# Row-gated scaling over 16,384 rows: the last block stored row by row, its last row in two transfers of 120 and 8 partitions

## What was changed

The loads, the arithmetic and the first 63 stores stay. The store of block 63 is replaced: after both gains, ScalarE waits for the first row (j = 0) alone and stores it, 128 partitions x 16 KB; after the second row it stores that in two transfers, partitions 0 to 119 and partitions 120 to 127. The final wait on that buffer counts two more transfers.

```diff
+    LAST_CUT = P - P // PIECES
...
-            def rows(b, first, s):
+            def gains(first, s):
                 for j in range(R):
                     act.wait_ge(dot_done, first + j + 1)
                     add_one(s * R + j)
+
+            def rows(b, first, s):
+                gains(first, s)
                 act.wait_ge(scaled, first + R)
                 store(b, s)
+
+
+            def last_rows(b, first, s):
+                gains(first, s)
+                for j in range(R):
+                    c = slice(j * D, (j + 1) * D)
+                    act.wait_ge(scaled, first + j + 1)
+                    for q in ([slice(0, P)] if j < R - 1 else [slice(0, LAST_CUT), slice(LAST_CUT, P)]):
+                        act.dma_start(out_blocks[b][q, c], x[s][q, c]).then_inc(x_stored[s], 16)
...
-            for s in range(TAIL):
+            for s in range(TAIL - 1):
                 rows(ROUNDS * SLOTS + s, (ROUNDS * SLOTS + s) * R, s)
+            last_rows(BLOCKS - 1, (BLOCKS - 1) * R, TAIL - 1)
             for s in range(TAIL, SLOTS):
                 act.wait_ge(x_stored[s], ROUNDS * 16)
-            for s in range(TAIL):
+            for s in range(TAIL - 1):
                 act.wait_ge(x_stored[s], (ROUNDS + 1) * 16)
+            act.wait_ge(x_stored[TAIL - 1], (ROUNDS + R + 1) * 16)
```

## The computation

```python
xa = X @ alphas
val = X * xa[:, None]
return val + bias + X
```

## Baseline

| | us |
|---|---|
| median of three runs (lowest to highest) | 1247.68 (1247.35 to 1247.8) |
| profiled execution, its own time | 1247.65 |
| span of the profiled execution | 1245.8 |
| VectorE busy in the span | 1136.3 (91%) |
| ScalarE busy | 27.2 (2%) |
| a 4 MB load, median from issue to landing | 25.1 |
| a 4 MB store, median from issue to landing | 53.6 |

### Profiler output for the unedited kernel

The page is one execution under the profiler, slowest core; times in us unless marked ns, Lnnn a source line. Parts: engine busy times, 40 slices in busy tenths (PEclk is TensorE's granted clock), DMA queues, the critical chain, the costliest instruction groups (busy, mean ns, idle before and its releaser), DMA issues.

```text
span 1245.8 us, 1279 instructions
## 1 busy us (share of the span) xinstructions
DVE 1136.3 (91%) x384; ACT 27.2 (2%) x129; POOL 8.6 (1%) x6
## 2 busy tenths in 40 slices
DVE  5999999999998898988989989889898898988983
ACT  0000000000000000000000000000000000000000
POOL 2000000000000000000000000000000000000000
DMA  9999999999999999999999999999999999999998
GB/s 403 423 437 436 424 436 438 432 428 436 437 430 431 436 436 430 432 435 437 428 433 436 436 425 436 438 432 428 436 436 431 431 435 437 430 432 435 436 429 385
DMA packets 18514, 536.93 MB, mean 431 GB/s; under 512 B 2096, under 2 KB 2128, under 8 KB 2128
## 3 DMA queue, kind: packets, MB, share of 16 engines
q1 hardware_dynamic: 9216, 268.44, 50.0%
q10 hardware_dynamic: 9296, 268.47, 49.9%
HBM read 268.47 MB, written 268.44 MB: 431 GB/s over the span
## 4 chain that ended last, share of the span: by engine, by line
another core or an unknown queue 65%; DVE 15%; issue 10%; DMA 6%; SPq 1%; DVEq 0%; POOLq 0%; ACTq 0%
DVE products L93 9%; DVE x L100 6%; DMA out_y<-x 4%; DMA x<-in_r_X 2%; SPq L64 1%; DVEq L31 0%; POOLq L31 0%; SPq L71 0%; DVEq L91 0%; DVEq L119 0%; ACTq L133 0%; POOLq L82 0%; DVEq L114 0%; POOLq L166 0%
## 5 line engine op out<-in xcount | busy, mean ns | idle before, releaser
L93 DVE SCALAR_TENSOR_TENSOR products<-x,alphas_all 128x4096 f32<-128x4096 f32 x128 | 571.1, 4461 | 90.5 <-DMA x<-in_r_X 73.4
L100 DVE SCALAR_TENSOR_TENSOR x<-x,gain,bias_all 128x4096 f32<-128x4096 f32 x128 | 568.1, 4480 | 0.0
L130 ACT ACTIVATE gain<-dot 128x1 f32<-128x1 f32 x128 | 26.0, 203 | 1167.9 <-DVE products L93 1167.9
L93 DVE DVE_READ_ACCUMULATOR products<-x,alphas_all 128x1 f32 x128 | 18.0, 141 | 0.0
L82 POOL PARTITION_BROADCAST alphas_all<-x x1 | 4.3, 4292 | 10.0 <-DMA x<-in_alphas_bias 10.0
L84 POOL PARTITION_BROADCAST bias_all<-x x1 | 4.3, 4297 | 0.0
L130 ACT ACT_TABLE_LOAD x1 | 1.3, 1283 | 23.1 <-DVE products L93 23.1
L166 POOL MEMSET const-bfloat16-1.0<- 128x1 bf16 x1 | 0.1, 101 | 0.0
L166 POOL MEMSET const-uint8-127<- 128x1 uint8 x1 | 0.1, 101 | 0.0
L166 POOL MEMSET const-float32-0.0<- 128x1 f32 x1 | 0.1, 98 | 0.2 <-issue 0.2
L166 POOL MEMSET const-float32-1.0<- 128x1 f32 x1 | 0.1, 98 | 0.0
## 6 DMA issues: line engine op xcount, KB each, us to landing
x<-in_r_X SPq DMA_DIRECT2D x64, 4096.0 KB, 25.1
out_y<-x ACTq DMA_DIRECT2D x64, 4096.0 KB, 53.6
x<-in_alphas_bias ACTq DMA_DIRECT2D x1, 32.0 KB, 9.6
out_y<-in_r_X ACTq DMA_DIRECT2D x1, 1.0 KB, 11.3
```

The lines of the kernel that those rows point to most:

```text
L93: nc.vector.scalar_tensor_tensor(products[:], x[s][:, j * D:(j + 1) * D], 1.0, alphas_all[:], ALU.mult, ALU.mult, accum_out=dot[:, k:k + 1 ...
L100: nc.vector.scalar_tensor_tensor(row, row, gain[:, k:k + 1], bias_all[:], ALU.mult, ALU.add).then_inc(scaled, 1)
L130: nc.scalar.activation(gain[:, k:k + 1], dot[:, k:k + 1], ACT.Copy, bias=1.0).then_inc(gain_ready, 1)
```

## Timing with the edit

New time over old: 1.0025, so close to no change.

The change makes the kernel slower: 1250.79 us, median of nine runs (1249.72 to 1251.66), against 1247.65 us before (nine runs, 1247.15 to 1247.88). The ratio is 1.0025 with a 95% interval of 1.0017 to 1.0033. The profiled execution took 1250.29 us, its span is 1248.5 us against 1245.8.

The account below looks back on a forecast made before the run. The prediction took the kernel to be bound by its DMA engines, at the end too. Earlier issue counted nothing; the likelier sparing of the lagging engine took 0.5 us off 1247.7, giving 1247.2 us, range 1246.2 to 1248.5.

Parts of the forecast that it names:

- An earlier issue of the first half is worth nothing, as the engines have no idle time: Last store: its first half can be issued some 4.4 us before 1226.82, but busy engines make this worth nothing.
- 120 partitions go to 15 engines and the other 8 to eight: Second row's transfers: fifteen engines take eight packets each, sparing the sixteenth 4.9 us; eight engines gain 0.6 us each.
- One engine lags behind the others, and the change spares it eight packets: Kernel's end: one engine lags about 1.3 us; if spared, the end comes 0.6 to 1.2 us earlier, held somewhat likelier.
- every 16 KB packet was priced at 0.61 us: Last block's second row: eight packets of 16 KB were priced at 4.9 us, one more packet at 0.6 us.
- the laggard among the eight engines that get one packet more: Kernel's end: if the lagging engine is one of the eight given an extra packet, the end is 0.6 us later.
- The strongest way to slower: Second row: 120 partitions over only eight engines, the other eight on the same ones; end 3.6 us later, 1251.3; slower 0.07.

## Review

### Why the prediction was wrong

The prediction was 1247.2 us, no change, with a range to 1248.5; the kernel takes 1250.79 us, 0.25% more than the 1247.65 before.

**The main cause.** The cut of the second row makes packets longer, on the engine that ends last too. (A packet is what one partition sends in one transfer: 32 KB in the old store, 16 KB in the new ones.) With the last block stored row by row but its second row in one transfer of 128 partitions, the kernel took 1247.62 us, as before, and each of the 256 packets of 16 KB took 0.61 us. With the cut at 120 partitions 40 of them took longer, and two of these, 2.33 and 1.44 us, lie on the path of the engine that ends last.

**An earlier issue of the first half is worth nothing, as the engines have no idle time: right.** The first half of the last store was issued over 4 us earlier in the kernel with the second row uncut, and that kernel is within 0.1% of the old one.

**120 partitions go to 15 engines and the other 8 to eight: right.** The 4-byte packets, one for each engine's part as read above, rose by 23, which is 16 + 15 + 8 less the 16 of the old store. The kernel with the 120 partitions alone counts 15 more than before (2111 against 2096), and the change 8 more than that (2119).

**One engine lags behind the others, and the change spares it eight packets: half right.** In the kernel before one engine ends at 1244.85 us, alone for its last packet of 1.21 us. But it was not the spared one, if the engine that comes last out of block 62 is the same in both kernels: with the change, that engine has eight packets of the 120 partitions and one of the 8. It gained a packet in place of losing eight. The ends were also misread: a window enters a packet by its start. The lagging packet starts at 1243.64 and lasts to 1244.85, not 1243.75 (the windows show its 66 GB/s from 1243.5 to 1244, and 0 behind it); the other engines end from 1242.49 to 1243.40, not by 1242.5.

**The step that failed: every 16 KB packet was priced at 0.61 us.** The prediction weighed the case that came, the laggard among the eight engines that get one packet more, and priced it at 0.6 us. The path of the last engine gives the sum for the two profiled executions, whose last packets end at 1244.85 and 1247.64 us, 2.79 apart: the eight packets of the first row took 7.47 us in place of 4.89 (+2.59), the ninth packet of the second row 0.61, the packets at half the size 0.07 (16 of 0.611 against 8 of 1.213), and this engine had come to the last block 0.50 us earlier than in the execution before (1234.67 against 1235.17): 2.59 + 0.61 + 0.07 - 0.50 = 2.77. So the ninth packet cost its 0.6 us as priced, and 2.59 us came from packets of the row before it, which the prediction left at 0.61 us each. The medians differ by 3.1 us; the profiled execution, 1250.29 us, is below its median, and what the other executions lost more was not traced.

**Where the stretched packets come from.** The two long packets belong to the first row, whose transfer of 128 partitions was not touched and shows no long packet when the second row is uncut. The first of them began at 1238.37 us. By then 11 of the other 15 engines had finished that row (all 15 did so from 1237.62 to 1239.07) and stood in the second, dealt out in another way, while the laggard still had two packets of the first row to move. Just before, at 1238.24, one packet of the second row had begun that took 1.99 us; no other packet over 0.7 us began until 1239.10. The two other kernels with a transfer of 120 partitions show such a pair as well: with the second row sent elsewhere in HBM, 2.15 and 2.23 us from 1238.24 and 1238.33; with the 8 partitions left out, after one of 0.75 us, 1.86 and 2.14 us from 1238.27 and 1238.68. It looks as if an engine that runs ahead meets the one behind and slows it; that is read from the times, and no run shows the meeting itself.

What they might collide on was narrowed down. It isn't the number of transfers: two of 128 partitions took 1247.62 us, one of 128 and one of 120 took 1250.27. It isn't the ninth packet: with the cut at 112 and 16 partitions the path of the last engine has eight, and the kernel still took 1248.92 us (ratio 1.0014, 1.0002 to 1.0027), the last three packets of the laggard's first row lasting 1.57, 1.44 and 2.61 us in the profiled execution. It isn't the transfer of 8 partitions: without it the kernel took the 1250.27 us just given. The distance of 32 KB between the rows in HBM isn't it either: with the second row sent to rows 20 KB apart it took 1251.44 us, with 41 long packets in place of 40. What is left is not settled: the reading of SBUF, or a path between it and the engines, would fit these runs, but none of them shows it, and one other distance does not rule out HBM altogether. What the traces do show is that the loss goes with the division over the partitions: every traced kernel with a transfer of fewer partitions has packets of 16 KB over 0.7 us (17 to 60 of them), and the one row by row with 128 each has none (615 ns at most).

The estimate that most packets of the second row take 1.2 us asks for too much, though: with two halves of 64 partitions it gives 1252.5 us, and 1250.38 was measured. Eight transfers of 16 partitions took 1250.73. With the halves, the engine that ends last is, by its path, one that was not behind when the block began: seven of its eight packets of the second row are long. So which engines meet, at what, and how they share it stays open; no run here names them.

**The strongest way to slower** was priced at 1251.3 us, close to what came, but by a mechanism that did not happen: 120 partitions over eight engines, fifteen each. The transfer used 15. That the time was near was luck.

### What to carry to other kernels

Where the DMA engines are never idle (in the kernel here a share of 0.98 to 1.00 from 1210 to 1240 us), a transfer of all 128 partitions is worth keeping whole: here every cut of the second row by partitions (at 120, 112 or 64, or into eight of 16) lost 1.2 to 3.1 us by the medians, while a cut by columns, row by row, lost nothing. Count what each engine gets, but do not price a packet of one division at what it costs in another, above all while a transfer of the old division is still under way on the engine that lags. To see such a loss, divide the rate by the DMA share in the windows of the stretch: from 1238 to 1244 us it was 434 GB/s before and 326 after.

### What the runs showed that was not expected

- One engine arrives at the last block 1.4 to 1.5 us behind the next-to-last in the kernel before (completions of block 62 at 1233.72 and 1235.17 us); with the last block stored row by row and the second row uncut, one completion of block 62 is again the last, at 1235.23, and the next before it at 1233.82. What delays it no run here shows.
- With the second row in eight transfers of 16 partitions a 16 KB packet lasted up to 3.1 us, beside others of 0.61 us in the same stretch. The share of busy time does not tell the two apart: a long packet counts as busy for all of its time.
- The extra packet time does not set the time by itself: 13.1 us in the profiled execution with the cut at 112 went with 1251.75 us, 39.3 us in that with eight transfers of 16 with 1250.8 us. What counts is how much of it falls on the engine that ends last: the first had 3.79 us of it there, all on the engine that was behind already (1567 + 1444 + 2613 less three times 611 ns). For the second no single path could be put together.
